# A two-layer graph kernel: new order of the first three and last two graphs, W2's bound from sums of absolute values, beta by W2 on TensorE, zero-tile products during the first loads

**Profiler page.** How to read it: one execution, slowest core, us unless ns; L and a number is a source line. 1 busy time by engine, 2 the same in 40 slices (tenths; PEclk the granted TensorE clock), 3 DMA queues, 4 the chain that set the end, 5 groups by cost and what they waited for, 6 DMA issues and landing times.

```text
span 2409.8 us, 39582 instructions
## 1 busy us (share of the span) xinstructions
PE 2369.6 (98%) x11910; PEld 1378.7 (57%) x11910; DVE 1844.8 (77%) x5547; ACT 1048.6 (44%) x1946; POOL 12.1 (1%) x20
## 2 busy tenths in 40 slices
PE   6999999999999999999999999999999999999997
PEld 4555555555555555555555555555555555555553
DVE  6777777777777777777777777777777777777775
ACT  3444444444444444444444444444444444444443
POOL 2000000000000000000000000000000000000000
PEclk8999999999999999999999999999999999999999
DMA  5223323232322333232323323232332333232222
GB/s 186 64 75 82 82 72 82 75 83 72 85 76 78 79 78 83 72 85 74 80 76 81 82 72 83 74 83 72 85 80 75 80 76 83 72 85 77 77 55 55
DMA packets 328659, 191.92 MB, mean 80 GB/s; under 512 B 276720, under 2 KB 293120, under 8 KB 328640
## 3 DMA queue, kind: packets, MB, share of 16 engines
q1 hardware_dynamic: 328384, 190.90, 30.3%
q0 software_dynamic: 256, 0.79, 0.1%
HBM read 90.97 MB, written 33.55 MB: 52 GB/s over the span
## 4 chain that ended last, share of the span: by engine, by line
PE 96%; DVE 2%; ACT 1%; DMA 0%; issue 0%; SPq 0%; DVEq 0%; ACTq 0%
PE u_ps L481 9%; PE u_ps L482 9%; PE h_ps L343 9%; PE u_ps L487 9%; PE h_ps L349 9%; PE h_ps L344 9%; PE l_ps L349 5%; PE xw_ps L344 5%; PE xw_ps L343 5%; PE l_ps L343 5%; PE l_ps L344 5%; PE xw_ps L349 5%; PE l_ps L421 2%; PE gx_ps L358 1%; PE y_ps L504 1%; PE l_ps L427 1%
## 5 line engine op out<-in xcount | busy, mean ns | idle before, releaser
L481 PE MATMUL u_ps<-w_hi,zT_hi 128*128 128x512 f16 x1024 | 391.6, 382 | 4.4 <-DMA zT_lo<-z_lo 4.4
L343 PE MATMUL h_ps<-w_hi,gxT_hi 128*128 128x512 f16 x1024 | 391.2, 382 | 4.3 <-DVE w_lo L958 4.3
L482 PE MATMUL u_ps<-w_lo,zT_hi 128*128 128x512 f16 x1024 | 390.1, 381 | 0.0
L344 PE MATMUL h_ps<-w_lo,gxT_hi 128*128 128x512 f16 x1024 | 389.8, 381 | 0.0
L608 ACT ACTIVATE G_hi<-adj_ps 128x128 f16<-128x128 f32 x128 | 35.4, 277 | 648.3 <-PE y_ps L504 648.3
L888 DVE SCALAR_TENSOR_TENSOR h<-h_ps,dn,b_all 128x512 f32<-128x512 f32 x256 | 191.4, 748 | 79.7 <-PE h_ps L349 78.6
L349 PE MATMUL h_ps<-w_hi,gxT_lo 128*128 128x512 f16 x1024 | 241.9, 379 | 0.0
L487 PE MATMUL u_ps<-w_hi,zT_lo 128*128 128x512 f16 x1024 | 241.9, 379 | 0.0
L343 PE MATMUL xw_ps<-w_hi,xT_hi 128*128 128x512 f32 x512 | 226.5, 442 | 8.9 <-DVE w_lo L956 8.9
L343 PE MATMUL l_ps<-w_hi,xT_hi 128*128 128x512 f32 x512 | 226.3, 442 | 0.0
L768 DVE COPY dsum<-adj_ps 128x2 f32<-128x2 f32 x128 | 20.4, 159 | 252.4 <-ACT G_hi L608 252.4
(11 more groups left out here) (128 smaller groups left out, 4534.8 us busy)
## 6 DMA issues: line engine op xcount, KB each, us to landing
x_in<-in_x_pair SPq DMA_DIRECT2D x128, 512.0 KB, 3.5
out<-y_out SPq DMA_DIRECT2D x128, 256.0 KB, 2.3
adj_in<-in_adj_pair SPq DMA_DIRECT2D x128, 128.0 KB, 2.0
stage_a<-in_W0T SPq DMA_DIRECT2D x4, 512.0 KB, 6.8
stage_b<-in_W1T SPq DMA_DIRECT2D x4, 512.0 KB, 9.9
stage_a<-in_W2T SPq DMA_DIRECT2D x4, 512.0 KB, 5.3
zT_hi<-z_hi SPq DMA_TRANSPOSE x128, 3.3
zT_lo<-z_lo SPq DMA_TRANSPOSE x128, 3.2
```

The source lines that it names most:

```text
L343: nc.tensor.matmul(ps[:, :], hi[:, k * P:(k + 1) * P], w_hi[k], start=(first and k == 0), stop=False)
L344: nc.tensor.matmul(ps[:, :], hi[:, k * P:(k + 1) * P], w_lo[k], start=False, stop=False)
L481: nc.tensor.matmul(u_ps[:, :], zT_hi[:, p, k, :], w2_hi[:, k, :], start=(k == 0), stop=False)
L482: nc.tensor.matmul(u_ps[:, :], zT_hi[:, p, k, :], w2_lo[:, k, :], start=False, stop=False)
```

**Starting point.**

| what | value |
|---|---|
| median of 3 runs | 2412.13 us |
| the profiled execution, time / span | 2411.67 / 2409.8 us |
| TensorE / VectorE / ScalarE / GpSimd busy | 2369.6 / 1844.8 / 1048.6 / 12.1 us |
| one graph in the loop (xw_ps of graph 126 to that of 127: 2334.27 to 2352.65) | 18.38 us |
| TensorE busy in 0 to 15 us / 15 to 93 us | 1.69 us / all but about 15 us |
| first product by W0 / first by W1 (graph 0) / first iteration of the loop | 14.08 / 42.2 / 92.7 us |
| granted clock in 15:20, 25:30, 40:50, 50:60, 60:70 us | 1.00, 0.71, 0.66, 0.83, 1.00 |
| granted clock in 2380:2390, 2390:2400, 2400:2410 us | 1.00, 0.66, 0.81 |
| one fp32 product 128x512 (L469), as two instructions, starts | 62.0 and 62.4 us |
| VectorE: start of iteration 3 (h of graph 1, second half) | 76.6 us |

**Task.**

```python
def layer0(x, adj, W):                       # W: 512 x 1024
    agg = einsum('bij,bjf->bif', adj, x) / maximum(adj.sum(-1, keepdims=True), 1e-6)
    return relu(concatenate([x, agg], 2) @ W.T)

def hypergraph_conv(x, adj, W, b):
    H = (adj != 0)
    w = adj[:, 0, :]                          # first row of adj
    Dn = inverse_or_0(H @ w); Be = inverse_or_0(H.sum(1))
    return Dn * (H @ (Be * (H.T @ (x @ W.T)))) + b

def layer1(x, adj, W1, b1, gamma, beta, W2, b2):   # W1: 1024 x 512, W2: 512 x 1024
    h = layer_norm(relu(hypergraph_conv(x, adj, W1, b1)), gamma, beta)
    return hypergraph_conv(h, adj, W2, b2) + x

x = layernorm(x + layer0(x, adj, W0))
out = layernorm(x + layer1(x, adj, W1, b1, gamma, beta, W2, b2))
```

**Change tried.** Seven things: (1) `warm_up`: 24 products of a zeroed fp16 tile at TensorE's start; (2) the loads of x 1 and x 2 come before W1 and W2; (3) the first three iterations are written out in a new order on TensorE, ScalarE and VectorE; W0's products of graph 2 now come before graph 0's W1 products, W2's of graph 0 come as one block; (4) W2's bound is the sum of absolute values, accumulated by ScalarE, where VectorE took the maximum; the scales `WEIGHT_TOPS` and `U_SCALE` follow; (5) beta by W2 is eight fp32 products on TensorE of beta spread over 128 columns (made by GpSimd); (6) the late factor `dn` is made for two graphs; (7) iteration 128 on TensorE has graph 127's W1 products before the second half of graph 125's W2 products. The loop and the other engines' last iterations stay as they were.

```diff
-WEIGHT_TOP = 256.0
+WEIGHT_TOPS = (256.0, 2.0 ** 14)
+WARM = 24
 AGG_SCALE = 8.0
-U_SCALE = 2.0 ** -12
+U_SCALE = 2.0 ** -18
...
             load_adj(1, 1)
+            load_x(1, 1)
             for j in range(PIECES):
                 ks = slice(j * KD // PIECES, (j + 1) * KD // PIECES)
                 sp.dma_start(stage_b[:, ks, :], w1_dram[:, ks, :]).then_inc(w1_loaded[j], 16)
-            load_x(1, 1)
+            load_x(2, 2)
             load_adj(2, 2)
             for j in range(PIECES):
                 sp.wait_ge(w_lo_done, W0_ORDER.index(j) + 1)
                 ks = slice(j * KH // PIECES, (j + 1) * KH // PIECES)
                 sp.dma_start(stage_a[:, ks, :], w2_dram[:, ks, :]).then_inc(w2_loaded[j], 16)
-            load_x(2, 2)
             load_adj(3, 3)
...
+            nc.gpsimd.memset(warm[:, :], 0.0).then_inc(warm_made, 1)
...
-            for k in range(1, KH):
-                pool.wait_ge(v_multiplied, k + 1)
-                if k > 1:
-                    pool.wait_ge(v_added, k - 1)
-                before = v_terms[:, 0, :] if k == 1 else v_sum[:, :]
-                nc.gpsimd.tensor_tensor(v_sum[:, :], before, v_terms[:, k, :], ALU.add).then_inc(v_added, 1)
+            pool.wait_ge(scales_loaded, 16)
+            for k in range(KH):
+                nc.gpsimd.tensor_scalar_mul(beta_rows[:, k, :], ones[:, :], scales[:, 1, k:k + 1]).then_inc(
+                    beta_spread, 1)
...
             def spread_v():
                 pe.wait_ge(top_found, 2)
-                pe.wait_ge(v_added, KH - 1)
-                nc.tensor.matmul(u_ps[:, :], ones[:, :], v_sum[:, :], start=True, stop=True).then_inc(v_ready, 1)
+                pe.wait_ge(beta_spread, KH)
+                for k in range(KH):
+                    pe.wait_ge(w2_loaded[k * PIECES // KH], 16)
+                    done = nc.tensor.matmul(u_ps[:, :], beta_rows[:, k, :], stage_a[:, k, :], start=(k == 0),
+                                            stop=(k == KH - 1))
+                done.then_inc(v_ready, 1)
+            def warm_up():
+                pe.wait_ge(warm_made, 1)
+                for k in range(WARM):
+                    nc.tensor.matmul(h_ps[1][:, :], warm[:, 0:P], warm[:, :], start=(k == 0), stop=(k == WARM - 1))
...
+            def w1_passes(g):
+                w1_high_passes(g, 0)
+                w1_high_passes(g, 1)
+                w1_low_passes(g, 0)
+                w1_low_passes(g, 1)
+            def w2_passes(g, p):
+                w2_high_passes(g, p, 0)
+                w2_high_passes(g, p, 1)
+                w2_low_passes(g, p)
+            warm_up()
+            pe.wait_ge(ident_made, 1)
+            make_G(0)
+            xw_high_passes(0)
+            l0_high_passes(0)
+            xw_low_passes(0)
+            transpose_adj(0)
+            l0_low_passes(0)
+            neighbours_high(0)
+            make_G(1)
+            neighbours_low(0)
+            xw_high_passes(1)
+            l0_high_passes(1)
+            xw_low_passes(1)
+            spread_max(0)
+            transpose_adj(1)
+            l0_low_passes(1)
+            aggregate_x1_high(0, 0)
+            aggregate_x1_low(0, 0)
+            neighbours_high(1)
+            make_G(2)
+            neighbours_low(1)
+            xw_high_passes(2)
+            l0_high_passes(2)
+            xw_low_passes(2)
+            l0_low_passes(2)
+            w1_passes(0)
+            aggregate_x1_high(1, 1)
+            transpose_adj(2)
+            aggregate_x1_low(1, 1)
+            neighbours_high(2)
+            make_G(3)
+            neighbours_low(2)
+            spread_max(1)
+            spread_v()
+            w1_passes(1)
+            xw_high_passes(3)
+            l0_high_passes(3)
+            xw_low_passes(3)
+            aggregate_x1_high(2, 2)
+            transpose_adj(3)
+            l0_low_passes(3)
+            aggregate_x1_low(2, 2)
+            neighbours_high(3)
+            make_G(4)
+            neighbours_low(3)
+            w1_passes(2)
+            w2_passes(0, 0)
+            aggregate_u_high(0, 0)
             with pe.Fori(4, GRAPHS - 4, 4) as i:
                 for e in range(4):
                     iteration(i + e if e else i, e)
-            for i in range(GRAPHS - 4, GRAPHS + LAST + 1):
+            for i in range(GRAPHS - 4, GRAPHS):
+                iteration(i, i % 4)
+            aggregate_u_low(GRAPHS - 4, 0)
+            aggregate_x1_high(GRAPHS - 1, 3)
+            aggregate_x1_low(GRAPHS - 1, 3)
+            w2_high_passes(GRAPHS - 3, 1, 0)
+            w1_passes(GRAPHS - 1)
+            w2_high_passes(GRAPHS - 3, 1, 1)
+            w2_low_passes(GRAPHS - 3, 1)
+            aggregate_u_high(GRAPHS - 3, 1)
+            for i in range(GRAPHS + 1, GRAPHS + LAST + 1):
...
-            def v_products():
-                act.wait_ge(w_lo_done, W2_AT)
-                act.wait_ge(scales_loaded, 16)
+            def w2_sums():
                 for k in range(KH):
                     act.wait_ge(w2_loaded[k * PIECES // KH], 16)
-                    nc.scalar.activation(v_terms[:, k, :], stage_a[:, k, :], ACT.Identity,
-                                         scale=scales[:, 1, k:k + 1]).then_inc(v_multiplied, 1)
+                    nc.scalar.activation(w2_hi[:, k, :], stage_a[:, k, :], ACT.Abs,
+                                         accum_out=col_max[:, 2 + PIECES + k:3 + PIECES + k]).then_inc(col_max_done, 1)
...
+            xT_high(0, 0)
+            weights_high(0, 1)
+            G_high(0, 0)
+            weights_high(1, W1_AT)
+            xw_high(0)
+            adjT_high(0)
+            xT_high(1, 1)
+            root0(0)
+            G_high(1, 1)
+            x1_high(0, 0)
+            xw_high(1)
+            adjT_high(1)
+            weights_high(W1_AT, W1_AT + 1)
+            xT_high(2, 2)
+            weights_high(W1_AT + 1, W2_AT)
+            gxT_high(0)
+            root0(1)
+            w2_sums()
+            G_high(2, 2)
+            x1_high(1, 1)
+            relu(0, 0)
+            relu(0, 1)
+            xw_high(2)
+            adjT_high(2)
+            gxT_high(1)
+            root_h(0)
+            z_full(0)
+            z_high(0, 0)
+            xT_high(3, 3)
+            root0(2)
+            weights_high(W2_AT, len(parts))
+            iteration(3, 3)
...
             def w2_top():
-                for j in range(PIECES):
-                    dve.wait_ge(w2_loaded[j], 16)
-                nc.vector.reduce_max(col_max[:, 2 + PIECES:2 + PIECES + KH], stage_a[:, :, :], axis=AX_X,
-                                     apply_absolute_value=True).then_inc(col_max_done, 1)
                 dve.wait_ge(scales_loaded, 16)
                 nc.vector.scalar_tensor_tensor(out=gamma_abs[:, :], in0=scales[:, 0, :], scalar=-1.0,
                                                in1=scales[:, 0, :], op0=ALU.mult, op1=ALU.max).then_inc(
                     gamma_abs_done, 1)
-                dve.wait_ge(col_max_done, 1)
+                dve.wait_ge(col_max_done, KH)
...
+            dve.wait_ge(consts, 5)
+            incidence(0, 0)
+            weight_column(0, 0)
+            guard_count(0)
+            invert_count(0)
+            scale_incidence(0)
+            sum_adj(0, 0)
+            guard_deg(0)
+            invert_deg(0)
+            scale_adj(0, 0)
+            xT_low(0, 0)
+            weights_low(0, 1)
+            degree_sums(0)
+            G_low(0, 0)
+            weights_low(1, W1_AT)
+            guard_degree(0)
+            positive_degree(0)
+            invert_degree(0)
+            node_bias_scale(0, 0)
+            incidence(1, 1)
+            weight_column(1, 1)
+            guard_count(1)
+            invert_count(1)
+            scale_incidence(1)
+            w1_top(0)
+            adjT_low(0)
+            xw_low(0)
+            sum_adj(1, 1)
+            guard_deg(1)
+            invert_deg(1)
+            xT_low(1, 1)
+            w1_top(1)
+            residual0(0, 0)
+            stats0(0)
+            w1_top(2)
+            dve.wait_ge(st0_done, 1)
+            incidence(2, 2)
+            aggregate0()
+            weight_column(2, 2)
+            guard_count(2)
+            invert_count(2)
+            sum_adj(2, 2)
+            invert_root0(0)
+            normalise_x1(0, 0)
+            w1_top(3)
+            w1_all()
+            spread_top(0)
+            degree_sums(1)
+            scale_adj(1, 1)
+            G_low(1, 1)
+            x1_low(0, 0)
+            weight_scale(0)
+            guard_deg(2)
+            invert_deg(2)
+            scale_incidence(2)
+            node_scale(0, 0)
+            guard_degree(1)
+            positive_degree(1)
+            invert_degree(1)
+            node_bias_scale(1, 1)
+            xw_low(1)
+            adjT_low(1)
+            xT_low(2, 2)
+            weights_low(W1_AT, W1_AT + 1)
+            residual0(1, 1)
+            stats0(1)
+            weights_low(W1_AT + 1, W1_AT + 2)
+            gxT_low(0)
```

(119 more changed lines are left out.)

**Estimate beforehand.** Between the first and last three graphs TensorE was taken as the bound, 18.38 us a graph, so only ramp and drain could move: 2412.1 - 9.5 + 2.5 = about 2405 us, range 2397 to 2411.

**Effect.** About level: a run takes 0.26% more time than it did.

The change makes the kernel slower: 2417.59 us median over 9 runs (2416.17 to 2421.05) against 2411.74 us for the kernel before on the same chips (2410.59 to 2412.55). The ratio is 1.0026, 95% interval 1.0018 to 1.0035. The profiled execution took 2417.09 us for a span of 2415.3 us, 5.5 us more than the 2409.8 us before.

The account below looks back on a forecast made before the run.

Parts of the forecast that it names:

- The ramp: Before the loop, first three graphs: the loop should start near 83 us instead of 92.7, 9 to 10 us gained.
- The eight fp32 products: Ramp, beta through W2 on TensorE: eight products where there was one, at 0.8 us about 6 us more, mostly in gaps.
- VectorE's stretch from W1's low parts to graph 3's G_lo: Ramp: some 26 us of VectorE work where it had 30, and fewer waits, ending about 67 instead of 76.6 us.
- The maximum over W2: Ramp, VectorE's queue: this 4.32 us instruction, behind TensorE's 4.6 us wait for graph 3's G_lo, drops out of VectorE's work.
- The small end of the ramp term: Ramp's start: TensorE's first product near 10 us instead of 14.1; 3.5 us credited, as G_high(0) waits for the warm-up.
- The drain: Last graphs: u_lo of graph 125 stays before h of graph 127 in VectorE's order; 2 to 3 us lost.
- The way in which it could end slower: Warm-up products at 0.43 us, clock falls back, fp32 products on the path: ramp gains nothing, drain loses; 2415 us; slower 0.04.

**Why the prediction was wrong.**

2405 us was forecast, with 2397 to 2411 us as the range and 0.69 on faster; 2417.59 us was measured.

**The main cause of the slowdown.** In two places the order on TensorE made another engine's queue wait. In the ramp (the first three graphs), beta by W2 became eight fp32 products on TensorE behind W2's bound. They take 8.88 us; VectorE, whose next instruction is the copy of v, waits 6.8 us for them, and z's low part, W2's low parts and all of iteration 3 stand behind that copy, and TensorE's own W1 products of graph 1 come as much later. This was tested on kernels that bring z to the W2 products by plain DMA copies instead of DMA transposes; with that edit alone the kernel before takes 2409.25 us and the changed one 2416.46 us. With seven of the eight products left out the latter took 5.8 us less (2410.66 us). With all eight moved to where TensorE was idle it took 5.9 us less (2410.60 us), so the place is the cause and not the amount. In the drain (the last graphs), graph 127's W1 products came first on TensorE while VectorE kept u_lo of graph 125, which needs W2 products that TensorE now makes later, ahead of h of graph 127; with TensorE's old order put back alone the kernel took 3.1 us less (2413.32 instead of 2416.46 us).

**The ramp: forecast 9.5 us gained, measured 2.9 us lost.** This is the step that failed, in three of its terms.

- *The eight fp32 products: "about 6 us more, mostly in gaps".* The number holds only at the upper clock level, where the 16 instructions take 6.92 us, as seen where they ran early, and the gap was not there. In the changed kernel they begin after TensorE has idled for 4.7 us waiting for the bound, at the lower level (granted clock 0.50 over 50:60 us, 0.84 over 60:70 us), and take 8.88 us. TensorE does idle in the ramp, but at 47 to 51 us; the place given to the products is ahead of an engine that waits for them. The prediction looked at TensorE's gaps and did not ask what VectorE's queue holds next. With the products moved to 47 us the loop started 5.9 us earlier. The Trainium skill, "FP8 and Floating Point Precision", section "TensorE Precision Notes", says that true fp32 takes four passes through the array; the trace agrees, with 0.87 us for one product of 512 columns (6.92 / 8) against 0.22 us for an fp16 one.
- *VectorE's stretch from W1's low parts to graph 3's G_lo: "some 26 us of work where it had 30" and fewer waits, from 38 to 67 us.* From the end of W1's low parts to graph 3's G_lo VectorE needed 39.9 us (39.8 to 79.7). The idle times marked in that stretch are 4.29, 1.18, 2.96, 6.81 and 0.24 us, 15.5 us together, so 24.4 us were work: the work was sized well, the waits were not. Before, the same stretch took 35.9 us with 4.4 us of marked waits. So 7 us less work met 11 us more waiting, and the stretch also began at 39.8 us and not at 38. Besides the 6.81 us, 4.29 us are graph 2's G_hi behind ScalarE's eight sums of W2, and 2.96 us are graph 3's xT_hi behind both z activations, as ScalarE's timeline shows them. The order of ScalarE's queue makes these two by that reading; no run tested what either is worth.
- *The maximum over W2.* Its 4.32 us left the path and brought nothing: the bound is ready for spreading at 53.73 us, before at 53.84 us. ScalarE has the sums at 45.3 us, but VectorE takes them up only at 53 us, after the statistics of h of graph 0. From there the bound is read back 1.9 us later than before, because the reading stands behind xT_lo in VectorE's queue, though TensorE had spread the bound by 54.9 us. The prediction counted the removed instruction as time gained; it was gained as idle time.

The small end of the ramp term came out better than forecast: the first W0 product comes 5.4 us earlier (3.5 us had been credited), at the upper clock level (products 0.23 us apart), and at the end of graph 1's neighbour products 5.8 us are still in hand. With the fp32 products out of the way, 2.7 us of it are left at the start of the loop (89.65 against 92.35 us, with copies of z).

**The drain: forecast 2.5 us lost, measured 2.6 us.** Here the mechanism was named in advance, VectorE's unchanged order with u_lo of graph 125 ahead of h of graph 127, and is now shown. u_lo was forecast to end near 2384.2 and h near 2385.7 us, in the old trace's time; 2.9 us later for the ramp they would be 2387.1 and 2388.6 us, and they ended at 2387.2 and 2388.5 us. Where ScalarE and VectorE were made to follow TensorE's order, the kernel took 4.2 us less than with the order as changed (2412.27 against 2416.46 us). Not all of that is the wait: in the profiled executions z_hi of graph 127 comes 2.8 us earlier in its stretch, and behind it another 2.9 us are gained, because the last W2 products run at 0.22 us each instead of 13 at 0.43 us (the ramp of this execution was 2.0 us longer).

**The way in which it could end slower**, with slow zero products and the fp32 products on the path, was put at 2415 us and 0.04. Half of it happened: the fp32 products sat on the path and the drain's loss remained. The other half did not: the 24 zero products took 7.21 us, ended at 8.5 us, and the real products behind them followed 0.23 us apart. That the time came near its 2415 us is in part luck: it had the ramp gain nothing because the clock falls back, and the ramp lost 2.9 us although it stayed up behind the zero products. The chance was too small because the forecast placed the products "mostly in gaps".

What adds up: taking off 5.9 us for the products and 3.1 us for the drain from 2416.46 us gives 2407.5 us, 1.8 us below the kernel before with copies (2409.25 us). That sum was not run as one kernel; it is an estimate, for which the two are taken to add, of what the rest of the change brings.

**What to carry to other kernels.**

Idle time of an engine is only a place for more work if no other engine's next instruction waits for that work: before moving work into a gap, look up what stands next in the queue of its reader. A removed instruction is worth what the milestone behind it moves, not its duration; here 4.32 us of maximum moved the bound by 0.1 us. When one engine's order is changed, the orders of the engines that drain it have to be changed with it, or the early result waits in the queue behind the late one. This goes for each of them: with VectorE's queue put right, z_hi of graph 127 waited in ScalarE's.

**What the runs showed that was not expected.**

- Two kernels whose ramps are instruction for instruction the same (the changed one with copies, and that one with iteration 128 in its old order) started their loops at 95.55 and 97.49 us. The granted clock over 30:40 us was 0.83 in the one and 0.58 in the other, and the eight fp32 products took 8.68 and 9.42 us. Runs of these kernels spread over 2.8 to 5.3 us (the changed one with copies from 2414.93 to 2418.84 us), those of the kernel before with copies over 2.6 us. The two ran on different chips, so the chip is not excluded as the cause; but on one chip, too, the second kernel has seven runs at 2413.0 to 2413.6 us and three at 2415.5 to 2415.8 us. The kernel before spread over 3.2 us in 31 runs, so it is not shown that the new ramp repeats less well. Single traces of such a ramp must not be compared to better than 2 us. The Trainium skill, "TensorE: Matmul & The Clock Gate", section "What's actually happening", says that the number of products at the lower clock changes from run to run of one kernel; the 8.68 and 9.42 us fit that, though they are of two kernels.
- The last W2 products of the kernel run at 0.43 or at 0.22 us each; this made the drain 53.2 us long in one kernel and 56.1 us in another whose z_hi was equally early. In the first, 2.9 us lay between TensorE's W2 products for graph 126 and the last ones, and none was slow; in the others 5.0 to 7.3 us lay between, and 8 to 13 of 16 were slow. The number does not follow the gap: with 5.0 us it was 8 in one kernel and 13 in another. What sets it is open. The spacings are those that the same page of the Trainium skill gives in "Wait — 56ns, not 53.3ns?" for 512 columns at the two clock levels.
- The granted clock of the first 20 us does not show the level. It reads 1.00 over 15:20 us in the kernel before, where the products follow each other after 0.43 us; there only the spacing tells.
